# The nine taps of B and C's depthwise convolution set between the last taps of the last channel pair

**Trace summary.** How to read it: one execution, slowest core, us unless ns; L and a number is a source line. 1 busy time by engine, 2 the same in 40 slices (tenths; PEclk the granted TensorE clock), 3 DMA queues, 4 the chain that set the end, 5 groups by cost and what they waited for, 6 DMA issues and landing times.

```text
span 847.2 us, 17216 instructions; the slowest of 8 cores (843.9 to 847.2 us)
## 1 busy us (share of the span) xinstructions
PE 747.4 (88%) x6768; PEld 616.9 (73%) x6768; DVE 724.7 (86%) x1167; ACT 603.4 (71%) x1215; POOL 217.9 (26%) x213
## 2 busy tenths in 40 slices
PE   0399598999999999999999999999989996899995
PEld 0254476778778777878787787778767785799995
DVE  4689499999999999999999899999985552389996
ACT  0263569787878878796888788787876851588884
POOL 2005621112122211211122221111113100155655
PEclk9999799999999999999999999999989997799998
DMA  8800000000000000000000000000000001011111
GB/s 259 257 1 1 0 1 2 2 20 2 20 2 21 20 2 20 2 19 2 21 1 21 20 2 20 2 19 2 21 1 20 21 2 40 11 57 53 61 57 66
DMA packets 17776, 24.67 MB, mean 29 GB/s; under 512 B 2816, under 2 KB 14240, under 8 KB 17312
## 3 DMA queue, kind: packets, MB, share of 16 engines
q1 hardware_dynamic: 17696, 23.57, 8.7%
HBM read 17.28 MB, written 6.29 MB: 28 GB/s over the span
## 4 chain that ended last, share of the span: by engine, by line
PE 53%; DVE 20%; ACT 16%; issue 6%; DMA 2%; POOL 1%; SPq 1%; DVEq 0%; POOLq 0%; ACTq 0%
PE proj L570 8%; PE proj L559 6%; DVE conv_out L1145 6%; PE turned L804 5%; PE proj L522 5%; DVE bc_acc L1191 3%; PE y_sums L689 3%; PE y_sums L679 3%; PE ring L814 3%; ACT state_diag L844 3%; PE y_sums L814 3%; ACT conv_out L844 2%; ACT L844 2%; PE ring L724 2%; ACT y_affine L844 2%
## 5 line engine op out<-in xcount | busy, mean ns | idle before, releaser
L1145 DVE SCALAR_TENSOR_TENSOR conv_out<-conv_in,w_conv,conv_out 128x512 f32<-128x512 f32 x336 | 258.6, 834 | 10.4 <-ACT conv_out L844 10.4
L427 POOL TENSOR_TENSOR ln_rs<-ln_vm,minus_half 128x1 f32<-128x1 f32 x32 | 17.6, 549 | 456.7 <-DVE ln_vm L1372 456.7
L570 PE MATMUL proj<-gate,w_out 128*128 128x256 f32 x540 | 124.8, 386 | 4.2 <-DVE xb L1200 3.6
L570 PEld LDWEIGHTS proj<-gate,w_out 128*128 128x128 f32 x540 | 102.8, 193 | 20.7 <-issue 6.6
L844 ACT ACT_TABLE_LOAD x66 | 84.7, 1283 | 2.5 <-PEq L1480 1.3
L844 ACT ACTIVATE y_affine<-turned,chan 128x128 f32<-128x128 f32 x192 | 70.0, 461 | 1.4 <-PE turned L578 1.4
L844 ACT ACTIVATE gate<-proj 128x512 f32<-128x512 f32 x48 | 28.3, 589 | 59.6 <-PE proj L559 59.4
L844 ACT ACTIVATE state_diag<-state 32x512 f32<-32x512 f32 x96 | 59.9, 624 | 12.3 <-DVE state L1340 11.6
L844 ACT ACTIVATE x_d<-conv_out,d_chan 128x128 f32<-128x128 f32 x192 | 59.3, 392 | 0.0
L679 PE MATMUL y_sums<-state_diag,cs 96*64 96x384 f32 x256 | 48.4, 499 | 10.2 <-ACT state_diag L844 10.2
L559 PE MATMUL proj<-xz_hi,w_z_hi 128*128 128x256 f32 x288 | 53.1, 293 | 4.4 <-issue 4.4
(11 more groups left out here) (178 smaller groups left out, 1713.8 us busy)
## 6 DMA issues: line engine op xcount, KB each, us to landing
xb<-in_x SPq DMA_DIRECT2D x8, 768.0 KB, 13.0
xres<-in_x SPq DMA_DIRECT2D x16, 384.0 KB, 4.0
out<-gate SPq DMA_DIRECT2D x32, 192.0 KB, 1.9
gate<-in_w_xbc SPq DMA_DIRECT2D x1, 1152.0 KB, 9.9
conv_out<-in_w_z SPq DMA_DIRECT2D x1, 1152.0 KB, 8.6
w_out<-in_w_out SPq DMA_DIRECT2D x1, 1152.0 KB, 11.8
xres<-in_band_c SPq DMA_DIRECT2D x1, 220.5 KB, 2.7
mix<-in_to_group SPq DMA_DIRECT2D x2, 48.0 KB, 8.1
```

The costliest lines, as they stand in the source:

```text
L427: e.tensor_tensor(ln_rs[:, 0:1], ln_vm[:, 0:1], minus_half[:, 0:1], ALU.pow).then_inc(y_rstd, 1)
L570: mm = e.matmul(proj[1][:, n * HALF:(n + 1) * HALF], w_out[:, k, m * P:(m + 1) * P], gate[:, h, k], start=(k == 0), stop=(k == ZC - 1))
L1145: e.scalar_tensor_tensor(out=acc, in0=conv_in[:, c, dy:ROWS + dy, dx:dx + W], scalar=w_conv[:, c, tap:tap + 1], in1=acc, op0=ALU.mult, op1 ...
```

**Old kernel.**

- time, median of 3: 848.94 us (848.42 to 849.52)
- profiled execution, span of its slowest core: 847.2 us
- spans of all cores: 843.9 to 847.2 us
- mean granted TensorE clock of the cores: 0.970 to 0.982
- PE busy: 747.4 us (88%)
- DVE busy: 724.7 us (86%)
- ACT busy: 603.4 us (71%)
- POOL busy: 217.9 us (26%)
- chain that ended last: PE 53%, DVE 20%, ACT 16%, issue 6%

**Reference program.**

```python
def layer0(x):                       # x: (8, 64, 64, 384), on _gn(x); x + this is the result
    zxbcdt = xf @ W_in               # z 768, x 768, B 16, C 16, dt 12 columns
    dt  = softplus(dt + dt_bias)
    xBC = silu(depthwise_conv3x3(xBC) + b_conv)     # 768 + 32 channels, nine taps each
    y   = ssd_minimal_discrete(x_inner * dt, A * dt, B, C, 64)   # scan in chunks of 64 positions
    y   = y + x_inner * D
    y   = layernorm(y) * gamma + beta
    return (y * silu(z)) @ W_out

def layer1(x):                       # on _gn(x); x + this is the result
    s   = box_sum(box_sum(x, 1, 1), 2, 5)
    num = box_sum(s * s, 3, 20)
    d   = box_sum(box_sum(box_sum(x * x, 1, 1), 2, 5), 3, 20)
    return nan_to_num(num / (d * norm))
```

**Patch.** The run of nine taps leaves part 1 of the tile's last block. `bc_conv` now takes a range of taps, and the taps of the last pair are issued one by one; ahead of tap number k (10 to 15) of the last pair stand the taps of B and C that `BC_BEHIND[k]` names. So taps 0 to 3 of B and C stand in part 1, between the pair's taps 10, 11 and 12, and taps 4 to 8 in part 2, behind the first state update, between the pair's taps 13, 14 and 15. The waits for `bc_stored` and `silu_done` stand ahead of tap 0 alone. In the last block the silu of B and C now follows those of chunks 4 and 5 instead of leading them. The first tile's convolution of B and C stays as it was.

```diff
--- before.py
+++ after.py
@@ -60,7 +60,6 @@
 
 TAPS = 9
 PAIRS = ZC // 2
-BCP = PAIRS
 TPP = 2 * (TAPS - 1)
 TPT = PAIRS * TPP
 FIRST_DVE = 0, 1, 2
@@ -74,9 +73,11 @@
     [[], [(0, 0, 4)], [(0, 4, 10)], [(0, 10, 14)]],
     [[], [(0, 14, TPP), (1, 0, 6)], [(1, 6, 10)], [(1, 10, 12)]],
     [[], [(1, 12, TPP), (2, 0, 2)], [(2, 2, 7)], [(2, 7, 10)]],
-    [[], [(BCP, 0, TAPS), (2, 10, 13)], [(2, 13, TPP)], []],
+    [[], [(2, 10, 13)], [(2, 13, TPP)], []],
 ]
-SILUS = [(), (0, 1), (2, 3), (BC, 4, 5)]
+SILUS = [(), (0, 1), (2, 3), (4, 5, BC)]
+BC_PART = SUBS - 1
+BC_BEHIND = {10: (0, 2), 11: (2, 3), 12: (3, 4), 13: (4, 6), 14: (6, 7), 15: (7, TAPS)}
 IN_PROJ = [(1, (2, 3)), (1, (4, 5)), (1, (BC,)), (2, (0, 1))]
 
 OUT_PARTS = ((0, 1), (2,))
@@ -1173,14 +1174,15 @@
                 e.tensor_tensor(xz_lo[:], xb[:, :, n * HALF:(n + 1) * HALF], xz_hi[:].bitcast(F32),
                                 ALU.subtract).then_inc(xz_lo_ready, 1)
 
-            def bc_conv(t):
-
-                e.wait_ge(bc_stored, START + t + 1)
-                if t:
-                    e.wait_ge(silu_done, t * SILUS_PER_TILE)
+            def bc_conv(t, lo, hi):
+
+                if lo == 0:
+                    e.wait_ge(bc_stored, START + t + 1)
+                    if t:
+                        e.wait_ge(silu_done, t * SILUS_PER_TILE)
                 rows = BC_ROWS - 2
                 acc = bc_acc[:].rearrange("p (r w) -> p r w", w=W)
-                for tap in range(TAPS):
+                for tap in range(lo, hi):
                     dy, dx = tap // 3, tap % 3
                     src = bc_in[:, dy:rows + dy, dx:dx + W]
                     w = w_conv[:, BC, tap:tap + 1]
@@ -1273,7 +1275,7 @@
 
             e.wait_ge(buffers_cleared, 1)
             e.wait_ge(row0_stored, 1)
-            bc_conv(0)
+            bc_conv(0, 0, TAPS)
             conv_first_tile()
             per_head = e_masked.rearrange("p (n j k) -> p n j k", j=SJ, k=SG // NS)
             for c in range(2):
@@ -1297,10 +1299,10 @@
                 def conv_part(n):
                     if left:
                         for pair, lo, hi in CONV_PARTS[i][n]:
-                            if pair == BCP:
-                                bc_conv(t + 1)
-                            else:
-                                conv(t + 1, 1 - u, pair, lo, hi)
+                            for k in range(lo, hi):
+                                if i == BC_PART and pair == PAIRS - 1:
+                                    bc_conv(t + 1, *BC_BEHIND[k])
+                                conv(t + 1, 1 - u, pair, k, k + 1)
 
                 def add_half(q):
```

**Effect.** Faster: a run takes 1.1% less time than it did.

The changed kernel takes 839.14 us (838.83 to 839.73), against 849.17 us for the kernel before beside it: ratio 0.9885, 95% interval 0.9874 to 0.9897. VectorE, of which the forecast had the lag, is named in 5% of the chain that ended last, where it was 20%. In some executions the cores of a die ran at a lower granted clock and took longer; the times of runs in this document are of executions, and the lines of cores, without that, and in such executions the kernel before took 848.4 to 849.5 us.

A forecast was written before the change was run, and what follows sets the result against it. VectorE was taken to lag in a tile's last block, making TensorE wait twice; 0.9 us for each of six to seven tile changes gave 5.5 to 6.5, taken as 5.7 us: 843.2 us, 8 in 10 within 841.2 to 846.8.

The forecast's parts named there:

- the place and the direction: Tile's last block: moving five taps behind the first state update brings it 2 to 2.6 us sooner, ScalarE's spread 1.39 us sooner.
- the term of 0.9 us for each tile: TensorE's waits at L546 (last silu, 0.53 us) and L710 (copy of C, 0.39 us) close: 0.9 us for each tile.
- TensorE runs without a gap through the block: In a tile's last block TensorE meets VectorE's lag at two places only, L546 and L710.
- the last silu: At the tile's end, at 327.86 before, it was to end near 327.0, although B and C's now stands last.
- the forecast's 0.2 to 0.52 us: Cost of each of five small taps behind the state update, lengthening that 2.07 us stretch by 1.0 to 2.6 us.
- Six to seven: Number of tile changes in the scan over which the gain for each tile was counted, giving 5.5 to 6.5 us.
- The strongest way to a slower kernel: Five small taps cost over 0.6 us each, last silus come later, TensorE waits 0.5 us more each tile: 852.5 us; slower 0.06.

**Why the prediction had the place right and the size wrong.**

**Main cause.** The first six tile changes gave 8.4 us, about 1.4 us each (17.94 to 16.55 us, the stretch of TensorE from its transpose of the scaled B and C in a tile's last block to that in the next tile's first). The seventh gave 0.6 us where the granted clock was full in both profiles, and 2.2 us as the mean of the cores, since most of them had a stretch at the lower clock there before and not after. Outside the changes the kernel took 0.7 us longer, which leaves 9.9 us. Why the clock changed is open. At the six, ScalarE had sat idle 1.39 us for the state update, which stood on VectorE behind a run of nine small taps, those of B and C; that idle time is zero after the change. From there one row of ScalarE's work, with no further gap, led to the copy of C that TensorE needs for the next tile. Three kernels between the two vary the idle time on that row, and the tile change follows:

| kernel | gaps on ScalarE's row, us | tile change, us | less than before |
|---|---|---|---|
| before | 1.39 | 17.94 | |
| nine taps interleaved, all ahead of the update | 1.14 | 17.67 | 0.27 |
| two taps in a run behind the update | 0.59 | 17.14 | 0.80 |
| five taps in a run behind the update | 0.52 (for the last large tap) | 17.02 | 0.92 |
| changed: five behind, all interleaved | 0 | 16.55 | 1.39 |

Two kernels that leave VectorE's instructions as they were confirm the row. With two copies of ScalarE moved out of it, behind the copy of C, the kernel gained 4.7 us; with the same copies moved to a later place on it, nothing.

**Right: the place and the direction.** The prediction said that the run holds up the state update, that ScalarE idles 1.39 us for it, and that two waits of TensorE at the tile change would close: the one for the last silu, and the one for the copy of C. The spread of the state did start 1.5 us sooner against TensorE's work (5.01 us behind its transpose of the scaled B and C, where it was 6.53) and the copy of C 1.40 us sooner (10.93 us, 12.33), and from the second change to the sixth neither wait was left.

**Wrong: the term of 0.9 us for each tile.** The prediction took it from the idle times beside TensorE's two waits, 0.53 + 0.39 = 0.92; the tile change gave back 1.39. Start to start the same two stretches gave back 1.07 us (0.61 + 0.46). The idle time that stands beside a matmul begins at the modelled end of the matmul before it, and both matmuls now start 0.07 us ahead of that end, so it is less than what the engine loses. With the two copies of ScalarE that store a projected chunk moved behind the silus, the first of the two waits closed and the second grew from 0.39 to 1.00 us, and the kernel took 848.5 to 849.7 us: closing one wait gives nothing back as long as the chain behind it stays as long. With those copies behind the copy of C, that copy came 0.83 us sooner, the tile change was 0.85 us shorter and the kernel 4.7 us faster, with not one instruction of VectorE changed. The size stood at the head of the chain, 1.39 us of idle time; that all of it came off hung on the third place as well, which is told of next.

**Wrong: "TensorE runs without a gap through the block".** A third place, between the transpose and the step that adds the state into y, gave 0.32 us, which the prediction put at nothing. There TensorE's second output projection waits until VectorE has added the first one's result, which stood behind the same run of taps. From the timeline of before:

```profile
320.67 0.75 DVE L1200 TENSOR_TENSOR xb<-proj,xres 128x256 f32<-128x256 f32 x2
...
321.54 2.46 PEld L570 LDWEIGHTS proj<-gate,w_out 128*128 128x128 f32 x12 [0.29 <-issue]
321.57 2.83 PE L570 MATMUL proj<-gate,w_out 128*128 128x256 f32 x12
```

The sum is added at 321.42, and the matmul started 4.62 us behind the transpose of the scaled B and C (321.57 less 316.95), and 4.37 after: 0.25 of the 0.32 us. The row puts the wait down to "issue" and shows 0.29 us on the weight load only; that it is the wait for VectorE is read from the kernel and the order of these lines. All three places together are the 1.39. Without the third the gain would have been smaller: in the changed kernel the copy of C ends 11.19 us behind the transpose, and the matmul that needs it starts at 11.26, directly behind TensorE's own work. With that work 0.32 us later it would have started at 11.58, where it was 12.64 before, and a tile change would have lost some 1.07 us in place of 1.39 (an estimate from these rows). So ScalarE's row and TensorE's own came out within 0.1 us of each other; the prediction foresaw neither size, and that both gave nearly the same is luck.

**Wrong in size: the last silu.** The prediction put the end of the last channel pair's last tap between 1 us sooner and 0.6 us later, and let the last silu end 0.86 us sooner with it. The tap ended 0.63 us sooner, inside that; the silu ended 1.40 us sooner, all that ScalarE's row had gained. Before, the silus had not waited for the tap: it ended at 325.43, and ScalarE was at its two copies until 326.36. After, the tap ends at the moment at which ScalarE is free for the silus (321.09 and 321.11). The price of the small taps was within the forecast's 0.2 to 0.52 us: the five lengthened the stretch of taps behind the state update from 1.99 us (323.36 to 325.35) to 3.55 (317.45 to 321.00), 0.31 us each. The 0.52 was the mean of one tap of 1.46 us and seven of 0.39. A small tap takes 0.39 us to the next small tap, which waits for it (five in a run and the way to the large tap took 1.81 us), and 0.27 us to a large one, which doesn't. Left in runs, the five taps ended the pair's last tap so late that the silus waited 0.52 us for it, and the kernel took 842.7 us.

**Number of tile changes.** "Six to seven" was six of one kind and a last one of another. With 1.39 us for each of six and the 0.6 of the last at full clock the same sum would have given 840.0 us (848.9 less 8.3 and 0.6). The rest to 839.1 is the clock of the last change, which the prediction left out and which gave 1.6 us more, less the 0.7 us that the stretches outside the changes took longer.

**The side that lost.** The strongest way to a slower kernel, small taps over 0.6 us each between the large ones, did not come about: none of those five took more than 0.39. The order of the silus is no part of the gain: with the old order the changed kernel took 838.2 us. Nor is the gain VectorE's own time: with all nine taps interleaved but ahead of the state update the kernel took 847.1 and 847.4 us.

**What to carry to other kernels.**

When two engines hand over several times in a short stretch, don't add up the waits of the one that waits. Find the row of work on the other engine that runs without a gap into the last of them, and take the idle time at the head of that row: that is what can come off, until the next engine's own work binds; here it bound within 0.1 us of it. The Trainium skill, Perfetto Trace Analysis, section Optimization Strategy, says to find the gaps on the engine that is being optimized, and what ends them, and to make those dependencies start sooner; here the gaps on TensorE named the place, and the gap on ScalarE gave the size. Move work that others wait behind to where its own result is needed, and put other work between links that wait for one another: here the first alone gave 6.5 of the 10 us, the second alone 2.

**What the runs showed of the hardware.**

Two small taps took far longer than the others, at the same place before and after: tap 0 of B and C 1.02 us and tap 1 1.46 us, where the next take 0.35. GpSimd's two products run then. Timeline of before, GpSimd and VectorE:

```profile
312.14 1.47 POOL L440 TENSOR_TENSOR a_tri<-a_hi,upto_rel 128x768 fp32r<-128x768 f32 x1
...
312.67 1.02 DVE L1188 TENSOR_SCALAR bc_acc<-bc_in,w_conv 128x128 f32<-128x128 f32 x1
...
313.57 1.47 POOL L440 TENSOR_TENSOR a_tri<-a_lo,upto_rel 128x768 fp32r<-128x768 f32 x1
```

The first product ends at 313.61 and tap 0 at 313.69; the second ends at 315.04. After the change tap 1 ends at 311.47 and the second product at 311.32. Each of VectorE's two instructions ends within 0.15 us of the end of a product, and in each of the seven tile changes. In the first tile, beside two other products of GpSimd of 1.32 and 1.27 us, the same taps took 1.18 and 1.44 us and ended 0.09 and 0.15 us behind them. Of the nine large taps of the kernel before that start beside the first of the two products, eight took 1.96 or 1.97 us, where 0.74 is usual; `x_dt`, of which one input is in PSUM, took 0.95 us beside a product as elsewhere. The Trainium skill, SBUF — State Buffer, section "Who interferes with whom", says that a VectorE instruction with two inputs in SBUF contends with a GpSimd instruction that reads SBUF, and that this contention is an exclusive lock. The trace agrees for tap 1 with 1.46 us against 0.35; no run here took GpSimd's products away, so that cause is argued and not shown.

A tap that waits for the tap before it costs 0.12 us more than one with another chunk's tap between (0.39 against 0.27 us, start to start). The Trainium skill, VectorE: DVE Perf Modes, section "The DRAIN you can't avoid", has a row of copies take the same time with a wait after each as with one at the end. For these taps of 128 x 128 elements the wait was not free; the measurement decides here.
